# Matmul operands at multiples of 256 bytes, and another order of work over the first edges

### What does this kernel compute?

```python
h = layernorm(x)
m_in = concat([h[src], edge_attr], axis=1)                # 2500 x 640
m = relu(m_in @ W1.T + b1) @ W2.T + b2                    # two layers on every edge
agg = segment_sum(m, dst, num_segments=10000)
gi = agg @ W_ih.T + b_ih                                  # 3 gates of 512
gh = h @ W_hh.T + b_hh
r = sigmoid(i_r + h_r); z = sigmoid(i_z + h_z); n = tanh(i_n + r * h_n)
x = x + h + batch_norm((1 - z) * n + z * h)
h2 = layernorm(x)
# the two best of 8 experts by h2 @ Wg, each 512 -> 32 -> 512, and a shared expert
out = x + mixture(h2)
```

### What does the change do?

- Every fp32r tensor in SBUF (`place` with type F32R) begins at an offset that is a multiple of 256 bytes, where it was a multiple of 32; each row of the experts' first weights is padded from 1184 to 1280 bytes.
- The first group of edges is normalised two tiles at a time: statistics, power, shift and normalisation run on each half. The statistics stand ahead of the low part of W1's last two chunks on VectorE. The first group's four transposed tiles use four PSUM banks instead of two.
- The second group's statistics and normalisation, its first two transposes and its splits are placed among the first group's layers, and the high and low parts of W_ih's first two chunks ahead of, and among, those of the first sums.
- The last group's `product` waits for the low part of one chunk at a time.
- TensorE executes 14 transposes of the identity matrix ahead of the first rows and 8 between them and the first layer, into a PSUM bank that nothing reads.

```diff
@@ -61,6 +61,7 @@
...
+    ALIGN = 256
     GS = 2
@@ -70,7 +71,9 @@
...
             size *= n
-        at = cursor[0]
+        step = ALIGN if dt == F32R else 32
+        at = (cursor[0] + step - 1) // step * step
         cursor[0] = (at + size + 31) // 32 * 32
@@ -98,8 +101,10 @@
...
     region_f = cursor[0]
-    f1_hi = place("f1_hi", [P, DK, F1], F32R)
-    f1_lo, f1_raw = place_low("f1_lo", [P, DK, F1])
+    F1_PITCH = (4 * F1 + ALIGN - 1) // ALIGN * ALIGN // 4
+    f1_hi = place("f1_hi", [P, DK, F1_PITCH], F32R)
+    f1_lo, f1_raw = place_low("f1_lo", [P, DK, F1_PITCH])
     region_a = cursor[0]
@@ -526,6 +531,15 @@
...
+    HALVES = (slice(0, SUP // 2), slice(SUP // 2, SUP))
+    def fronts(g):
+        return g + len(HALVES)
+    def bank_of_rows(g, j):
+        return bank[2 + (j if g == 0 else j % 2)]
     LAST_BANKS = (1, 3, 4, 5, 6, 7)
@@ -652,7 +666,7 @@
...
             sp.wait_ge(agg, EC)
-            sp.dma_start(f1_raw[:, :, :], f1v).then_inc(f1_in, 16)
+            sp.dma_start(f1_raw[:, :, 0:F1], f1v).then_inc(f1_in, 16)
             sp.dma_start(f2_raw[:, :, :], f2v[:, 0:FW, :]).then_inc(f2_in, 16)
@@ -684,11 +698,12 @@
...
-            def front(g):
-                pool.wait_ge(var_e, g + 1)
-                pool.tensor_tensor(rs_e[:, :], ve_e[:, :], minus_half[0:R, :], ALU.pow).then_inc(rs_ready, 1)
-                pool.wait_ge(rs_ready, g + 1)
-                pool.tensor_tensor(nmr_e[:, :], nm_e[:, :], rs_e[:, :], ALU.mult).then_inc(nmr_ready, 1)
+            def front(g, of=slice(0, SUP)):
+                n = fronts(g) if of.stop == SUP else g + 1
+                pool.wait_ge(var_e, n)
+                pool.tensor_tensor(rs_e[:, of], ve_e[:, of], minus_half[0:R, of], ALU.pow).then_inc(rs_ready, 1)
+                pool.wait_ge(rs_ready, n)
+                pool.tensor_tensor(nmr_e[:, of], nm_e[:, of], rs_e[:, of], ALU.mult).then_inc(nmr_ready, 1)
@@ -707,7 +722,8 @@
...
             pool.wait_ge(consts, 3)
-            front(0)
+            for of in HALVES:
+                front(0, of)
             pool.iota(own_i[:, :], pattern=[[R, EC]], base=R, channel_multiplier=1).then_inc(iotas, 1)
@@ -771,9 +787,9 @@
...
-            def normalise(g):
-                act.wait_ge(nmr_ready, g + 1)
-                for j in range(SUP):
+            def normalise(g, of=slice(0, SUP)):
+                act.wait_ge(nmr_ready, 1 if g == 0 and of.start == 0 else fronts(g))
+                for j in range(SUP)[of]:
                     act.activation(xs[:, j, :], xs[:, j, :], ACT.Identity, bias=nmr_e[:, j:j + 1],
@@ -786,7 +802,7 @@
...
                 act.activation(m_hi[:, 0:DK, j * R:(j + 1) * R],
-                               bank[2 + j % 2][:, 0:DK * R].rearrange("p (k r) -> p k r", k=DK),
+                               bank_of_rows(g, j)[:, 0:DK * R].rearrange("p (k r) -> p k r", k=DK),
                                ACT.Copy).then_inc(t_hi, 1)
@@ -817,7 +833,8 @@
...
             attributes_hi(0)
-            normalise(0)
+            for of in HALVES:
+                normalise(0, of)
             for j in range(SUP):
@@ -825,14 +842,22 @@
...
                 layer1(0, b)
-            normalise(1)
-            for j in range(SUP):
+                if b >= 2:
+                    normalise(1, HALVES[b - 2])
+            for j in range(2):
+                transposed_hi(1, j)
+            for j in range(2):
                 messages_hi(0, j)
             attributes_hi(1)
-            for j in range(SUP):
+            for j in range(2, SUP):
+                messages_hi(0, j)
+            for j in range(2, SUP):
                 transposed_hi(1, j)
+            wih_hi_of(0)
             for f in range(DK):
                 sums_hi(0, f)
+                if f == 0:
+                    wih_hi_of(1)
@@ -844,8 +869,8 @@
...
                     layer1(g, b)
-                    if g == 1:
-                        wih_hi_of(b)
+                    if g == 1 and b < 2:
+                        wih_hi_of(b + 2)
                     if 1 < g < NSUP - 1 and b == 2:
@@ -883,17 +908,22 @@
...
-            def stats(g):
-                wait_from(dve, nmr_ready, g)
-                for j in range(SUP):
+            def stats(g, of=slice(0, SUP)):
+                if g > 0:
+                    dve.wait_ge(nmr_ready, fronts(g - 1))
+                for j in range(SUP)[of]:
                     dve.wait_ge(xs_in[j], 16 * (g + 1))
                     dve.bn_stats(st_e[:, j, :], xs[:, j, :]).then_inc(stats_e, 1)
-                dve.wait_ge(stats_e, SUP * (g + 1)).then_inc(held["dve"], 1)
-                for j in range(SUP):
+                dve.wait_ge(stats_e, SUP * g + of.stop).then_inc(held["dve"], 1)
+                for j in range(SUP)[of]:
                     dve.bn_aggr(mv_e[:, j, :], st_e[:, j, :]).then_inc(mv_ready, 1)
-                dve.wait_ge(mv_ready, SUP * (g + 1))
-                dve.tensor_scalar(nm_e[:, :], mv_e[:, :, 0], -1.0, None, ALU.mult)
-                dve.tensor_scalar(ve_e[:, :], mv_e[:, :, 1], EPS, None, ALU.add).then_inc(var_e, 1)
+                dve.wait_ge(mv_ready, SUP * g + of.stop)
+                dve.tensor_scalar(nm_e[:, of], mv_e[:, of, 0], -1.0, None, ALU.mult)
+                dve.tensor_scalar(ve_e[:, of], mv_e[:, of, 1], EPS, None, ALU.add).then_inc(var_e, 1)
+            def wih_lo_of(k):
+                dve.wait_ge(wih_hi_done, k + 1)
+                lo_of(wih_lo[:, k, :], wih_raw[:, k, :], wih_hi[:, k, :]).then_inc(wih_lo_done, 1)
@@ -935,8 +965,8 @@
...
-            def sums_lo(g):
-                for f in range(DK):
+            def sums_lo(g, of=slice(0, DK)):
+                for f in range(DK)[of]:
                     dve.wait_ge(a_hi_done, DK * g + f + 1)
@@ -1019,11 +1049,15 @@
...
             dve.memset(gval[:, :, :], -1.0).then_inc(dst_f_done, 1)
-            for n, at in enumerate((slice(0, 3), slice(3, K1))):
+            def w1_lo_of(n, at):
                 dve.wait_ge(w1_hi_done, n + 1)
                 lo_of(w1_lo[:, at, :], w1_raw[:, at, :], w1_hi[:, at, :]).then_inc(w1_lo_done, 1)
+            w1_lo_of(0, slice(0, 3))
+            for of in HALVES:
+                stats(0, of)
+            w1_lo_of(1, slice(3, K1))
             attributes_lo(0)
-            stats(0)
             for j in range(SUP):
@@ -1034,24 +1068,38 @@
...
                 layer1(0, b)
-            stats(1)
-            compare(0)
+                if b == 0:
+                    compare(0)
+                if b == 1:
+                    stats(1)
             dve.wait_ge(b2_in, 16)
-            layer2(0)
+            messages(0, 0)
+            for j in range(2):
+                transposed_lo(1, j)
+            messages(0, 1)
+            messages_lo(0, 0)
+            messages(0, 2)
+            messages_lo(0, 1)
             attributes_lo(1)
-            for j in range(SUP):
+            messages(0, 3)
+            messages_lo(0, 2)
+            messages_lo(0, 3)
+            for j in range(2, SUP):
                 transposed_lo(1, j)
...
             dve.wait_ge(bias_done, 1)
-            sums_lo(0)
+            wih_lo_of(0)
+            sums_lo(0, slice(0, 1))
+            wih_lo_of(1)
+            sums_lo(0, slice(1, DK))
...
                 layer1(1, b)
-                dve.wait_ge(wih_hi_done, b + 1)
-                lo_of(wih_lo[:, b, :], wih_raw[:, b, :], wih_hi[:, b, :]).then_inc(wih_lo_done, 1)
+                if b < 2:
+                    wih_lo_of(b + 2)
             stats(2)
@@ -1143,9 +1191,10 @@
...
                 pe.wait_ge(h_e, SUP * g + j + 1)
-                wait_from(pe, t_lo, SUP * g + j - 1)
+                if g > 0:
+                    pe.wait_ge(t_lo, SUP * g + j - 1)
                 for k in range(DK):
-                    last = pe.transpose(bank[2 + j % 2][:, k * R:(k + 1) * R], xs[:, j, k * P:(k + 1) * P],
+                    last = pe.transpose(bank_of_rows(g, j)[:, k * R:(k + 1) * R], xs[:, j, k * P:(k + 1) * P],
                                         ident[0:R, 0:R])
@@ -1200,7 +1249,7 @@
...
             def product(g, j):
-                if j == 0:
+                if j == 0 and g < NSUP - 1:
                     pe.wait_ge(a_lo_done, DK * (g + 1))
@@ -1210,18 +1259,29 @@
...
                             pe.wait_ge(wih_lo_done, k + 1)
+                        if c == EC - SUP and q == 0:
+                            pe.wait_ge(a_lo_done, DK * g + k + 1)
                         for a, w in ((a_hi, wih_hi), (a_hi, wih_lo), (a_lo, wih_hi)):
...
+            def keep_running(n):
+                for _ in range(n):
+                    pe.transpose(bank[7][:, 0:P], ident[:, :], ident[:, :])
             pe.wait_ge(consts, 2)
+            keep_running(14)
             for j in range(SUP):
                 transposes(0, j)
+            keep_running(8)
             layer1(0)
+            for j in range(2):
+                transposes(1, j)
             layer2(0)
-            for j in range(SUP):
```

(7 more changed lines are left out.)

### Where does the old version spend its time?

How to read it: one execution, slowest core, us unless ns; L and a number is a source line. 1 busy time by engine, 2 the same in 40 slices (tenths; PEclk the granted TensorE clock), 3 DMA queues, 4 the chain that set the end, 5 groups by cost and what they waited for, 6 DMA issues and landing times. The chain is left out here.

```text
span 1387.0 us, 22825 instructions
## 1 busy us (share of the span) xinstructions
PE 1333.9 (96%) x6398; PEld 1103.0 (80%) x6398; DVE 944.5 (68%) x2115; ACT 756.6 (55%) x1744; POOL 830.5 (60%) x1119
## 2 busy tenths in 40 slices
PE   4899999999969999999999999999999999999996
PEld 3678888887758888888888888888888888888884
DVE  3585443333467777777777777777777777777775
ACT  3341323211266666666666666666666666666652
POOL 3210241302467777777777777777777777777771
PEclk9999999999989999999999999999999999999998
DMA  8213435335633433333343333333343343433320
GB/s 318 71 46 114 152 129 173 113 113 200 217 114 119 137 116 133 122 127 133 116 136 121 129 127 123 132 125 129 117 133 124 126 136 114 136 121 129 126 102 31
DMA packets 62864, 179.58 MB, mean 129 GB/s; under 512 B 9328, under 2 KB 9968, under 8 KB 62704
## 3 DMA queue, kind: packets, MB, share of 16 engines
q1 hardware_dynamic: 46912, 99.20, 21.0%
q0 software_dynamic: 15920, 79.97, 17.3%
HBM read 141.86 MB, written 37.29 MB: 129 GB/s over the span
## 5 line engine op out<-in xcount | busy, mean ns | idle before, releaser
L1549 PE MATMUL bank<-whh_hi,x_hi 128*128 128x512 f32 x948 | 383.9, 405 | 11.3 <-DVE x L1495 10.4
L1549 PE MATMUL bank<-whh_lo,x_hi 128*128 128x512 f32 x948 | 375.5, 396 | 0.0
L1549 PE MATMUL bank<-whh_hi,x_lo 128*128 128x512 f32 x948 | 375.0, 396 | 0.0
L1549 PEld LDWEIGHTS bank<-whh_hi,x_hi 128*128 128x128 f32 x948 | 178.7, 188 | 52.2 <-DVE x L1495 10.8
L1549 PEld LDWEIGHTS bank<-whh_hi,x_lo 128*128 128x128 f32 x948 | 178.7, 188 | 44.4
L1549 PEld LDWEIGHTS bank<-whh_lo,x_hi 128*128 128x128 f32 x948 | 178.9, 189 | 39.1
L1295 POOL TENSOR_TENSOR rstd<-var_eps,minus_half 128x1 f32<-128x1 f32 x158 | 90.6, 574 | 153.3 <-DVE var_eps L479 153.3
L1286 POOL DMA_INDIRECT gates<-gates_in,slot_at x79 | 85.2, 1078 | 59.9 <-issue 45.7
L1455 DVE TENSOR_TENSOR h_lo<-bank,h_hi 128x512 fp32r<-128x512 f32 x79 | 54.6, 691 | 84.5 <-ACT h_hi L1390 84.5
L1340 POOL TENSOR_TENSOR n_pre<-r_hn,gates 128x512 f32<-128x512 f32 x79 | 102.8, 1302 | 13.4 <-POOL r_hn L1336 13.2
L1348 POOL TENSOR_TENSOR h_n<-h,n_gate 128x512 f32<-128x512 f32 x79 | 104.0, 1316 | 1.8 <-ACT n_gate L1404 1.8
(11 more groups left out here) (184 smaller groups left out, 3098.6 us busy)
## 6 DMA issues: line engine op xcount, KB each, us to landing
xt<-in_x SPq DMA_DIRECT2D x79, 256.0 KB, 2.8
x_lo_raw<-in_x_cols SPq DMA_DIRECT2D x79, 256.0 KB, 2.7
out<-y SPq DMA_DIRECT2D x79, 256.0 KB, 2.0
gates_in<-g_out SPq DMA_DIRECT2D x16, 768.0 KB, 3.8
wih_lo_raw<-in_wih_t SPq DMA_DIRECT2D x4, 768.0 KB, 12.4
whh_rows<-in_whh SPq DMA_DIRECT2D x4, 768.0 KB
whh_lo_raw<-in_whh_t SPq DMA_DIRECT2D x4, 768.0 KB, 8.4
gates_in<-late_out SPq DMA_DIRECT2D x6, 256.0 KB, 6.7
```

The costliest lines, as they stand in the source:

```text
L1549: last = pe.matmul(to[0:R, :], a[:, s, k * R:(k + 1) * R], w[:, k, q * D:(q + 1) * D], start=n == 0, stop=n == 3 * DK - 1)
```

### How long did it take before?

| what | before |
|---|---|
| time, median of 3 | 1388.26 us (1388.04 to 1388.4) |
| the profiled execution's own time | 1388.83 us |
| its span in the profile | 1387.0 us |
| TensorE matmul busy | 1333.9 us (96%), 6398 instructions |
| VectorE busy | 944.5 us (68%) |
| GpSimd busy | 830.5 us (60%) |
| ScalarE busy | 756.6 us (55%) |
| mean granted TensorE clock | 0.99 of full speed |
| DMA | 179.58 MB, mean 129 GB/s |

### What was expected?

TensorE was taken to bound the kernel nearly everywhere the change acts; 30 us from operand placement and 9 us from the edges' beginning gave 1388.3 - 30 - 9 = 1349 us, 8 times in 10 between 1325 and 1372.

### Faster or slower?

The edit saved 1.7% of the run time.

The changed kernel takes 1364.75 us (1364.58 to 1365.4, 4 runs), against 1388.33 us for the kernel before, timed beside it: a ratio of 0.983, with a 95% interval from 0.9813 to 0.9847. It is 23.6 us faster.

A forecast was written before the change was run, and what follows sets the result against it.

The forecast's parts named there:

- the placement of TensorE's operands: Gates, experts and edge stages: operands alike modulo 256 bytes shorten matmuls; 19, 7 and 4 us, 30 us together.
- the edges' beginning: Stages at 20, 50 and 80 us: earlier rows, moved transposes and a warm clock give back 9 us, less the idle transposes.
- TensorE bounds the loop before the change: Nodes' loop: TensorE never idles, one tile takes 12.47 us, and no other engine fills the period.
- Equal offsets modulo 256 bytes bring a gate matmul from 233.4 to 226.7 ns: Nodes' loop: 79 tiles x 36 gate matmuls x 6.7 ns save 19 us.
- absolute alignment would remove the whole stretch: Gate matmuls: 20 ns saved on each, time near 1285 us; chance 12%.
- the matmuls would not change: TensorE's matmuls: the change has no effect on them, time 1379 us; chance 13%.
- the operands' loads would collide: Common offset makes both operands' loads collide, matmuls rise 6.7 ns, time 1409 us; likeliest slower case, slower given 0.04.
- All that the loop's matmuls save reaches the end: Nodes' loop: no other engine fills the period, so the savings of 19 us (gates) and 7 us (experts) count fully.
- The experts' matmuls: Nodes' loop: 12 narrow and 7 wide per tile, taken as stretched like the gates, save 3.9 and 6.7 ns each, 7 us.
- The edge stages' matmuls: Edge stages: some 700 matmuls save 4 us through the placement.
- The fall of the granted clock behind that wait: Stage at 80 us: a granted clock of 0.83 costs 1.7 us, beside 2.6 us idle; a warm clock helps recover it.

### Why was the prediction right in its direction and too high in its gain?

The prediction was 1349 us, with a range from 1325 to 1372; measured were 1364.75 us, a gain of 23.6 us where 39 were forecast. The range holds the result because it was wide, not because its middle was well founded. It summed 30 us for the placement of TensorE's operands and 9 us for the edges' beginning. The traces show 12.1 and 11.3 us, the medians 14.6 and 9.7: with the placement alone in the kernel before, the trace's span fell from 1387.0 to 1374.9 us and the median from 1389.07 to 1374.47 us.

**TensorE bounds the loop before the change: right.** Taking 0.73 us per tile off VectorE in the kernel before left the period at 12.444 us and the time at a ratio of 0.9997.

**Equal offsets modulo 256 bytes bring a gate matmul from 233.4 to 226.7 ns: right.** It was read from the product with W_ih, whose operands lay alike by accident. The gates now follow every 227.5 ns in the mean. With all tensors at a multiple of 256 plus 224 the kernel took 1365.73 us and kept these distances; with the operands of each matmul 32 to 128 bytes apart it took 1379.46 us, and all five groups were back at 233 ns. The prediction's three other cases, that absolute alignment would remove the whole stretch, that the matmuls would not change, and that the operands' loads would collide, did not occur. Why unlike offsets slow a matmul is not shown by any run. The page "SBUF — State Buffer" of the Trainium skill (Who interferes with whom) gives TensorE one read port for the moving operand and another, independent one for weight loads. These runs do not show where the slowdown arises, but where the one operand lies against the other decides about 3% of a matmul's distance to the next (226.7 against 233.3 ns). The page "TensorE: Matmul & The Clock Gate" of the Trainium skill (Wait — 56ns, not 53.3ns?) states 215.7 ns for 512 columns back to back on a warm array; the closest that any steady row here comes is 226.7 ns.

**All that the loop's matmuls save reaches the end, since "no other engine fills the loop's period": this step failed, and it is the main reason for the miss.** The three other engines were busy for at most 79% of the loop, but a share of busy time does not tell how long a ring of dependences takes. From the r gate's sum through ScalarE, four steps of GpSimd and VectorE's chain back to the next r gate's sum it took about 12.33 us, as the period of the changed kernel shows; so it had been hidden about 0.11 us below TensorE's 12.44. Between 500 and 1250 us VectorE waited for GpSimd's last step 0.2 us in all before, and 57.2 us after. TensorE's own period fell to 12.204 us (measured with the ring shortened), and the ring, now the longer of the two, stopped the gain: TensorE waits in nearly every period for the second norm's rows. The first of the four transposes begins 0.29 instead of 0.23 us behind the last gate matmul, and the four take 0.41 instead of 0.35 us. With 0.73 us taken off the ring (one multiplication left out) the wait went, and the time fell from 1364.75 to 1354.85 us; the same cut had been worth nothing before the change. Of the 78 x 0.240 = 18.7 us that TensorE saved, 78 x 0.130 = 10.1 us were given back so. The loop brought 8.6 us in this sum (8.2 by the starts), not 26.

**The experts' matmuls were sized wrongly.** They were taken as stretched like the gates and priced at 7 us. The 12 matmuls of 296 columns took 1.71 us per tile before and after, though all their operands lie alike now, and the seven wide ones went from 1.63 to 1.62 us: 1 us together. That term rested on an analogy and on no row.

**The edge stages' matmuls: right.** 4 us were expected, and in the traces the placement alone brought the first tile's second expert layer from 415.51 to 411.75 us, 3.8 us.

**The edges' beginning: right in kind and about right in size.** 9 us were expected, the order of work brought 11.3 by the traces and 9.7 by the medians. The first layer starts 4.0 us earlier. It runs at 2.4 GHz from its first matmul, where it had begun at 1.2 GHz (every 427 ns) after a stretch in which TensorE was idle or did only transposes; without the idle transposes the span is 2.5 us longer and the timed median 1.3. The gap of 2.6 us among the second group's transposes, ahead of the first sums, is gone; waits of 1.4 us ahead of those sums and 0.8 us within them stand in its place, and from the first group's second layer to the second group's first layer TensorE took 22.3 us instead of 25.5. The wait of 2.5 us for W_ih's low parts at 80 us is gone. The fall of the granted clock behind that wait, counted at 1.7 us in the prediction, is no sure part of the gain: with one step of VectorE left out of the kernel before, the same wait stands in the trace and no fall follows. The last group's product no longer waits 1.4 us for the low part of the sums, but TensorE then waits 1.05 us for W_hh's low part, where it had waited 0.8.

The main cause of the measured outcome: 12.1 of the 23.4 us in the span come from operands that lie alike modulo 256 bytes (14.6 by the medians), 11.3 us (9.7) from the earlier work, nearly all of it in the first 120 us, and the loop gave only 8.2 us because the engines beside TensorE became its limit at 12.33 us per tile.

### What carries over to other kernels?

Before a gain on the bounding engine is multiplied by the number of iterations, look for the longest closed ring through the other engines, by starts in the timeline and not by busy shares: it is the floor under the new period. A cheap test is to leave out one step of that ring in both kernels. And where a matmul's distance from start to start differs between places of the same shape, compare where the two operands begin: giving all of them one offset modulo 256 bytes cost no time here, and of the two offsets tried, 0 and 224, one did as well as the other (1364.75 and 1365.73 us).

### What had not been expected of the hardware

- A matmul of 512 fp32r columns takes 226.7 ns where both operands lie equal modulo 256 bytes and 233 ns at 32, 64 and 128 bytes apart. At 96 it took 233.5 ns in one run, while the sums of the kernel before, with one part 96 and the other 64 bytes apart, took 230.3. What sets that value in between was not tried. That 256 bytes are the period, and not 512, rests on the sums alone: by the code's order of placement one of their pairs begins 18,688 bytes apart in the changed kernel, 73 times 256, and they follow every 227.0 ns.
- Equal offsets are not enough everywhere. The second expert layer, 512 columns wide, stays at 231 ns in the mean with all its operands alike (232.1 before), and the matmuls of 296 columns stay at 135 to 137 ns in a row.
- At the lower clock, 1.2 GHz, the same matmul follows every 427 ns, with operands 32 or 64 bytes apart (layer 1 and the gates of the kernel before) as with operands that lie alike (the gates of the changed kernel). The difference of 6.7 ns shows at the higher clock only.
